# A cross attention that sums its exponentials on ScalarE and packs its values four heads at a time

## The edit

With the new flag `summed`, which stage 1 alone sets: each head's values have 32 columns, all used (`w` is 32, so `together` is 4 and a batch of two quads fills one bank, `c["fills"]` is 1). The 256 exponentials of a row are summed by ScalarE with `accum_out`, into 16 columns a batch (`c["SUM"]`, two buffers). The result is copied out once a batch, transposed in one group of four (`("ot", p, b, 1)`), and divided with one reciprocal and one product. The columns of ones and the waits for them are gone from this stage.

```diff
@@ -646,15 +646,18 @@
             for _ in range(k):
                 yield
 
-        def attend(p, nh, quads, kn, get, pt=None, by="VVAA", va=None):
-
-            w = 512 // nh
+        def attend(p, nh, quads, kn, get, pt=None, by="VVAA", va=None, summed=False):
+
+            w = 256 // nh if summed else 512 // nh
             c = dict(p=p, nh=nh, w=w, dh=256 // nh, quads=quads, kn=kn, ppb=len(quads), np=B * len(quads), by=by)
             c["SM"] = [get(512).rearrange("p (q k) -> p q k", q=2) for _ in range(8)]
             c["PT"] = [(pt or get)(512) for _ in range(8)]
-            c["VA"] = [(va or get)(1024).rearrange("p (k s) -> p k s", k=2) for _ in range(2)]
+            c["VA"] = [(va or get)(nh * w * 2).rearrange("p (k s) -> p k s", k=2) for _ in range(2)]
+            c["fills"], c["summed"] = nh * w // 256, summed
             c["MX"] = [sml[:, 2 * i:2 * i + 2] for i in range(8)]
             c["REC"] = [sml[:, 16 + 16 * i:16 + 16 * i + nh] for i in range(2)]
+            if summed:
+                c["REC"], c["SUM"] = sml[:, 16:32], [sml[:, 32 + 16 * i:48 + 16 * i] for i in range(2)]
             c["RT"] = Banks(marks, (4, 5, 7))
             return c
 
@@ -745,9 +748,9 @@
             b, j = divmod(n, c["ppb"])
             if j == 0:
                 waits(T, *v_ready(b))
-            half = c["ppb"] // 2
-            if n and j % half == 0:
-                waits(T, ("o", p, *((b, 0) if j else (b - 1, 1))))
+            per = c["ppb"] // c["fills"]
+            if n and j % per == 0:
+                waits(T, ("o", p, *divmod(n // per - 1, c["fills"])))
             waits(T, ("pt", p, n, 1), ("pt", p, n, 3))
             q0 = P if kn[0] < 256 else 0
             together = P // c["w"]
@@ -800,7 +803,7 @@
             copy(q, c["PT"][n % 2 * 4 + i][:, 0:w], bank("turn", p, n, i)[:, 0:w]).then_inc(*q.sig("pt", p, n, i))
 
         def attend_act(c, prep, post, extra=None):
-            p, kn, ppb = c["p"], c["kn"], c["ppb"]
+            p, kn, ppb, nh = c["p"], c["kn"], c["ppb"], c["nh"]
             side = Aside(c, prep, post, extra, late_act(c["p"]))
             for n in range(c["np"] + 2):
                 b, j = divmod(n, ppb)
@@ -814,8 +817,10 @@
                         A.wait_ge(*at("max", p, n, i))
                         s, mx = c["SM"][n % 2 * 4 + i], c["MX"][n % 2 * 4 + i]
                         for q in range(2):
-                            A.e.activation(s[:, q, 0:kn[q]], s[:, q, 0:kn[q]], ACT.Exp, bias=mx[:, q:q + 1],
-                                           scale=-1.0).then_inc(*(A.sig("exp", p, n, i) if q else A.step()))
+                            at_sum = nh * q + c["quads"][j][i]
+                            A.e.activation(s[:, q, 0:kn[q]], s[:, q, 0:kn[q]], ACT.Exp, bias=mx[:, q:q + 1], scale=-1.0,
+                                           accum_out=c["SUM"][b % 2][:, at_sum:at_sum + 1] if c["summed"] else None).then_inc(
+                                *(A.sig("exp", p, n, i) if q else A.step()))
                 side.move()
                 result_out(A, c, n - 2)
                 evac_pt(A, c, n, 0)
@@ -826,11 +831,11 @@
 
         def result_out(q, c, n):
 
-            p, half = c["p"], c["ppb"] // 2
+            p, per = c["p"], c["ppb"] // c["fills"]
             b, j = divmod(n, c["ppb"])
-            if n >= 0 and j % half == half - 1:
+            if n >= 0 and j % per == per - 1:
                 q.wait_ge(*at("val", p, n))
-                i = j // half
+                i = j // per
                 if b and i == 0:
                     waits(q, ("ot", p, b - 1, 1))
                 copy(q, c["OTs"][:, 512 * i:512 * i + 512], PS[6]).then_inc(*q.sig("o", p, b, i))
@@ -838,6 +843,16 @@
         def post_pe(c, b):
             p, OTs = c["p"], c["OTs"]
             yield from pause(2)
+            if c["summed"]:
+                waits(T, ("o", p, b, 0))
+                r, before = c["RT"].take(("ot", p, b, 1), ("ob", p, b, 1))
+                waits(T, *before)
+                for q in range(2):
+                    for t in range(2):
+                        m = T.e.transpose(PS[r][:, tok(2 * q + t)], OTs[:, t * 256 + q * P:t * 256 + q * P + P], ident)
+                m.then_inc(*T.sig("ot", p, b, 1))
+                yield from pause(2)
+                return
             waits(T, ("o", p, b, 0), ("o", p, b, 1))
             for q in range(2):
                 r, before = c["RT"].take(("ot", p, b, q), ("ob", p, b, q))
@@ -868,6 +883,15 @@
         def post_dve(c, b, *ob_free):
             p, nh, dh, OB = c["p"], c["nh"], c["dh"], c["OB"]
             waits(V, *ob_free)
+            if c["summed"]:
+                V.wait_ge(*at("ot", p, b, 1))
+                V.e.reciprocal(c["REC"], c["SUM"][b % 2]).then_inc(*V.step())
+                V.wait_ge(*V.last())
+                V.e.tensor_tensor(OB.rearrange("p q (h d) -> p (q h) d", d=dh),
+                                  bank("ot", p, b, 1).rearrange("p (h d) -> p h d", d=dh), bc(c["REC"], dh),
+                                  ALU.mult).then_inc(*V.sig("ob", p, b, 1))
+                yield from pause(2)
+                return
             for q in range(2):
                 V.wait_ge(*at("ot", p, b, q))
                 o = bank("ot", p, b, q).rearrange("p (h w) -> p h w", w=c["w"])
@@ -885,7 +909,7 @@
                 yield
 
         def ones_columns(c):
-            for i, va in enumerate(c["VA"]):
+            for i, va in enumerate(() if c["summed"] else c["VA"]):
                 v = va.rearrange("p k (h w) -> p k h w", w=c["w"])
                 G.e.memset(v[:, :, :, c["dh"]:c["w"]], 0.0).then_inc(*G.step())
                 G.wait_ge(*G.last())
@@ -902,7 +926,7 @@
         def shared_1():
             own, spare = scratch((6656, 7680), (12800, 13824), (14848, SCRN)), [RING[:, o:o + 512] for o in range(10752, 12288, 512)]
             c = attend(1, 8, [range(0, 4), range(4, 8)], [2 * P, 2 * P], scratch((0, 3072), (5632, 6656)),
-                       lambda n: spare.pop() if spare else own(n), "AAAA", scratch((3328, 5376)))
+                       lambda n: spare.pop() if spare else own(n), "AAAA", scratch((3328, 5376)), True)
             get = scratch((11776, 12800), (13824, 14848))
             c["KB"], c["QB"] = ([get(512).rearrange("p (k s) -> p k s", k=2) for _ in range(2)] for _ in range(2))
             c["mrow"], c["mcol"] = SCR[:, 7680:9728], sml[:, 200:216]
@@ -982,7 +1006,7 @@
 
         def early_1_dve(c, b, name):
             waits(V, ("mrow",), (name, b, 1))
-            if name == "vp":
+            if name == "vp" and not c["summed"]:
                 waits(V, ("ones", 1, b))
             for m in range(2):
                 src = bank(name, b)[:, m * 256:(m + 1) * 256]
@@ -1022,7 +1046,8 @@
                 yield from values_in(c, b, "vp", w["bv"], "vpc")
 
         def values_in(c, b, src, bias, name):
-            waits(V, ("ones", c["p"], b % 2))
+            if not c["summed"]:
+                waits(V, ("ones", c["p"], b % 2))
             if b >= 2:
                 waits(V, ("val", c["p"], last_quad(c, b - 2)))
             for k in range(2):
@@ -1296,7 +1321,7 @@
         def ctx_ready_pool(c):
             p = c["p"]
             ones_columns(c)
-            waits(G, (f"w{p}",), ("ones", p, 0), ("ones", p, 1))
+            waits(G, (f"w{p}",), *([] if c["summed"] else [("ones", p, 0), ("ones", p, 1)]))
             if p == 4:
                 waits(G, ("itok",))
                 G.e.tensor_copy(c["sf"], c["sq"]).then_inc(*G.step())
```

## What the kernel has to compute

```
src_trans = (src @ W_src.T + b_src) * src_mask          # 512 columns
tgt_trans = (tgt @ W_tgt.T + b_tgt) * tgt_mask          # 256 columns
src_key, src_val = split(src_trans, 2, axis=2)          # 8 heads of 32
scores = einsum('bthd,bshd->bhts', q, k) / sqrt(32)
scores = where(src_mask == 0, -inf, scores)
attn = softmax(scores, axis=-1)                         # 256 x 256 per head
tgt_update = einsum('bhts,bshd->bthd', attn, v)
x = x + concat([tgt, tgt_update], axis=2) @ W_out.T + b_out
```

## The kernel as it stood

| | |
|---|---|
| Time, median of 3 runs | 2337.86 us (2336.58 to 2340.95) |
| The profiled execution | 2337.4 us, span 2335.3 us |
| TensorE busy | 1972.2 us, 84% of the span |
| VectorE busy | 1494.3 us, 64% |
| ScalarE busy | 1078.4 us, 46% |
| GpSimd busy | 752.9 us, 32% |
| The chain that ended last, by engine | TensorE 60%, VectorE 20%, ScalarE 10% |

### Its profile

The page is one execution under the profiler, slowest core; times in us unless marked ns, Lnnn a source line. Parts: engine busy times, 40 slices in busy tenths (PEclk is TensorE's granted clock), DMA queues, the critical chain, the costliest instruction groups (busy, mean ns, idle before and its releaser), DMA issues.

```text
span 2335.3 us, 34887 instructions
## 1 busy us (share of the span) xinstructions
PE 1972.2 (84%) x11970; PEld 1349.9 (58%) x11970; DVE 1494.3 (64%) x4706; ACT 1078.4 (46%) x2641; POOL 752.9 (32%) x780
## 2 busy tenths in 40 slices
PE   4888888998999999787669999667788798988679
PEld 3554556776565554555435778556655456666546
DVE  7666536545565567787521777689777855777763
ACT  2333343555433332666511465668676323666332
POOL 3122134110222232225450365465443322021353
PEclk9999998999999999999779999888899989999899
DMA  6999702000100002101151355400230100000100
GB/s 242 333 337 326 236 1 86 19 19 1 59 1 1 1 1 88 47 19 50 45 215 51 109 145 156 161 0 1 75 121 12 37 1 17 2 1 2 39 0 37
DMA packets 40302, 180.63 MB, mean 77 GB/s; under 512 B 6816, under 2 KB 24352, under 8 KB 36992
## 3 DMA queue, kind: packets, MB, share of 16 engines
q1 hardware_dynamic: 32496, 157.30, 19.9%
q0 software_dynamic: 7632, 21.11, 2.6%
HBM read 155.19 MB, written 98.89 MB: 109 GB/s over the span
## 4 chain that ended last, share of the span: by engine, by line
PE 60%; DVE 20%; ACT 10%; issue 4%; POOL 3%; another core or an unknown queue 2%; DMA 0%; DVEq 0%; POOLq 0%; SPq 0%; ACTq 0%
PE ps L217 39%; PE ps L740 4%; ACT BIG L817 4%; PE ps L712 3%; PE ps L759 3%; PE ps L2008 2%; DVE BIG L780 2%; ACT BIG L292 2%; PE ps L282 2%; PE ps L2020 1%; DVE BIG L292 1%; DVE XN L273 1%; PE ps L846 1%; DVE SML L258 1%
## 5 line engine op out<-in xcount | busy, mean ns | idle before, releaser
L217 PE MATMUL ps<-BIG 128*128 128x256 f16 (+2 forms) x1616 | 337.4, 358 | 27.1 <-DVE BIG L2619 12.9
L817 ACT ACTIVATE BIG<-BIG,SML 128x256 f32<-128x256 f32 (+1 forms) x768 | 302.6, 482 | 21.0 <-DVE SML L780 20.8
L217 PEld LDWEIGHTS ps<-BIG 128*128 128x128 f16 (+1 forms) x1616 | 221.0, 138 | 121.4 <-issue 65.5
L292 ACT ACTIVATE BIG<-ps 128x512 f32<-128x512 f32 (+1 forms) x288 | 154.0, 569 | 239.3 <-PE ps L740 187.5
L740 PE MATMUL ps<-CST,BIG 128*128 128x128 f32 x1408 | 218.3, 291 | 54.5 <-ACT BIG L817 41.1
L740 PEld LDWEIGHTS ps<-CST,BIG 128*128 128x128 f32 x1408 | 162.7, 147 | 128.1 <-ACT BIG L817 88.5
L637 POOL TENSOR_TENSOR BIG<-BIG 128x512 f16<-128x512 f32 x120 | 142.3, 1187 | 276.9 <-ACT BIG L571 248.6
L217 PE MATMUL ps<-XN,BIG 128*128 128x512 f16 x864 | 203.0, 390 | 14.4 <-ACT BIG L548 5.5
L780 DVE CUSTOM_DVE_ANT_0 BIG<-ps,BIG 128x256 f32<-128x256 f32 x512 | 181.2, 420 | 33.1 <-PE ps L712 24.4
L221 POOL TENSOR_SCALAR SML<-SML 128x4 f32<-128x4 f32 (+1 forms) x96 | 25.8, 269 | 491.0 <-DVE SML L261 212.3
L217 PE MATMUL ps<-WA,XT 128*128 128x256 f32 (+2 forms) x576 | 143.2, 392 | 27.2 <-DVE X L2178 7.1
(11 more groups left out here) (413 smaller groups left out, 3834.7 us busy)
## 6 DMA issues: line engine op xcount, KB each, us to landing
slots<-in_zeros SPq DMA_DIRECT2D x28, 2640.0 KB, 64.2
WA<-slots SPq DMA_DIRECT2D x95, 132.0 KB
BIG<-in_l1e SPq DMA_DIRECT2D x2, 4224.0 KB
BIG<-spread SPq DMA_DIRECT2D x16, 512.0 KB, 6.0
BIG<-in_l0e SPq DMA_DIRECT2D x8, 768.0 KB, 8.1
BIG<-in_ctxT SPq DMA_DIRECT2D x8, 512.0 KB, 6.3
BIG<-in_ctxT SPq DMA_DIRECT2D x16, 256.0 KB, 3.1
BIG<-in_ctx SPq DMA_DIRECT2D x16, 256.0 KB, 3.4
```

Source lines behind the costliest of these rows:

```text
L217: m = T.e.matmul(ps, l, r, start=i == 0, stop=i == len(pairs) - 1)
L292: return q.e.activation(o, i, ACT.Copy) if q is A else q.e.tensor_copy(o, i)
L817: A.e.activation(s[:, q, 0:kn[q]], s[:, q, 0:kn[q]], ACT.Exp, bias=mx[:, q:q + 1], scale=-1.0).then_inc(*(A.sig("exp", p, n, i) if q else ...
```

## On the chip

Change in run time: -0.6%.

The changed kernel took 2323.79 us (median of 5 runs, 2321.32 to 2327.04) against 2337.86 (5 runs, 2333.99 to 2340.95): ratio 0.994, 95% interval 0.9923 to 0.9956. The prediction was 2324.6 within 2319.5 to 2331.0. The profiled execution has a span of 2323.1 us, 12.2 less than before. The functions moved down a few lines: scores L712 to L715, transposes L740 to L743, values L759 to L762, exponentials L817 to L821, result transposes L846 and L858 to L852 and L873, division L874 and L883 to L888 and L890, key copy L1017 to L1041.

The account below looks back on a forecast made before the run. TensorE alone was taken to bound stage 1; gains of 14.1 + 3.5 + 0.3 = 17.9 us, less 4.6 lost to waits, net 13.3, gave a median of 2324.6 us, range 2319.5 to 2331.0.

Parts of the forecast that it names:

- Value groups and transposes: Stage 1: 16 value groups from 1.88 to 1.00 us gain 14.1; eight dropped result-transpose groups of 0.44 gain 3.5.
- the forecast's 0.88: Stage 1: the gain forecast for one value group, 1.88 us falling to 1.00.
- Steps with a division: Stage 1: 0.88 + 0.44 us gained each, less 0.3 in step 6, 0.4 in step 8, 1.3 in step 10.
- the 0.3 forecast: Step 6: transposes already wait for VectorE's division, now longer, so 0.3 us of the gain is lost.
- TensorE's pause for the key copy: Step 10: chain runs through ScalarE's activation, VectorE's subtraction and the key copy, so the step's gain, 1.3 us, is lost.
- Start: Start of stage 1: ScalarE's sums delay the first exponentials and TensorE behind them, 1.1 us lost.
- the term for the last batches: End of stage 1: four value groups and two transposes bring 3.2 of their 4.4 us, 1.2 lost.
- or if the clock fell: Stage 1: sign that the forecast is wrong; the granted clock was expected still 1.00 from 412 us on.
- its other sign: Stage 1: the forecast is wrong if TensorE's idle time there grew by more than 5 us.
- slower rival: Stage 1: TensorE pauses more, mean clock falls below 0.915; at 0.87, 8 us slower, 2345.9 us; chance 0.05.
- Everything behind it unchanged: Behind stage 1: stage 2 starts some 13 us earlier and nothing after it changes.
- ScalarE binds: Stage 1: accumulator reads overlap nothing, 0.19 us each instead of 0.09; gain only 7.6, so 2330.3 us; chance 0.18.

Follow-up runs that it names:

- run with VectorE a turn later: The changed kernel with VectorE's 128x1024 subtraction for stage 2 one piece of side work later, behind the key copy: 2320.1 us, ratio 0.9936.
- filled kernel: The changed kernel with 56 idle transposes of the identity put in TensorE's pauses, results unread: 2319.24 us, ratio 0.9936; 2320.52 us in a second run.
- run without sums: The changed kernel with no accumulator on the exponentials and the division by a constant that GpSimd writes once: 2317.26 us, ratio 0.9929.
- last kernel: The changed kernel with both the 56 idle transposes and VectorE's stage 2 work one turn later: 2315.61 us, ratio 0.9929.
- run with sums alone: The kernel before, with the 128 exponentials of stage 1 also summed by ScalarE and the sums not read: 2338.34 us, ratio 1.0016.

## Afterwards

### Why the prediction was right, and where it was not

The time was right, in part by luck: stages 1 to 3 gave 7.8 of the 13.3 us, and 4.2 came from stages 4 and 5, of which the prediction said nothing. Of its working the part to step 14 was right and the last part was not.

- *Value groups and transposes.* 1.88 to 1.00 us a group, as forecast, and 0.44 a group of transposes. Fifteen of the sixteen value groups are on the chain of before, not all: in step 14 the chain is on ScalarE instead. The steps of the chain can be read one by one, from scores to scores, in the timelines of PE. Odd steps from 3 to 13 gained 0.87 or 0.88 us each, the forecast's 0.88. Steps with a division: step 4 1.22, step 6 1.01, step 8 0.63, step 10 0.22, step 12 1.31. The forecast's terms were 1.32 less at most 0.1 for steps 4 and 12, less 0.3 or 0.4 for step 6, less 0.4 or 0.5 for step 8, and nothing left in step 10. Step 8 lost 0.2 or 0.3 more than that: TensorE waited 0.25 us for the division there (473.40), beside the wait for the key copy.
- *Waits.* In step 6 the transposes wait 0.88 us for the division, 0.57 before: the 0.3 forecast. In step 10 TensorE's pause for the key copy took up almost all that the step saved, as forecast, and the run with VectorE a turn later shows that it was this pause.
- *Start.* Forecast 1.1 us, measured 1.57 at the scores of step 2, of which 0.97 came back in step 2, so 0.6 remain. Counted from the first exponential, eight transposes began 0.9 us later (405.05 - 398.97 before, 406.27 - 399.27 after) and took 2.10 us instead of 1.45. The 0.65 belong to the clock, 0.66 from 406 to 411 in both kernels: in before the transposes were nearly done when it fell.
- *To step 14* the terms make 12 x 0.88 + 5 x 0.44 - 1.1 - 0.4 - 0.3 - 0.3 - 1.3 = 9.4 us; measured 9.9.
- *The last batches.* This is the step that failed. The rest of the 13.3, 3.9 us (3.2 of it the term for the last batches), should have come here, and 0.44 came. First, the prediction missed that the clock would fall in this part. From the scores of step 14 to the last projections before took 37.82 us (555.67 to 593.49), after 37.93, and the filled kernel, at the full clock, 34.72: the falls cost after 3.2 us. Second, the term was too large even at the full clock. Before had lost 0.46 of its 37.82 to a fall of its own (transposes at 591.71: 1.09 us, in the filled kernel 0.63), so the gain at the full clock is 2.6 us and not 3.9. The run without sums took 33.38 us for the same part, so 1.3 us went to the sums, in TensorE's waits for ScalarE. By its own sign ("or if the clock fell") the prediction was wrong here; TensorE's idle time, its other sign, grew by 3.5 us (8.9 of 170 us before, 12.4 of 158 after), under the 5. It had the clock as its slower rival, priced for the stage as a whole, with a mean clock under 0.915 as its condition; the mean was 0.99, so that rival did not decide, but a mean over the stage hid places of some 5 us.
- *Behind the stage.* "Everything behind it unchanged" was wrong by 2.6 us in stages 2 and 3. Both parts are the clock's: behind one pause in stage 2, and at the start and near the end of stage 3.
- *Rivals.* "ScalarE binds" fell for the stage: reads of 0.19 us cost 0.09 each (4.04 against 3.30 for eight exponentials), and the copies still wait for TensorE. In the last batches TensorE does wait for ScalarE, 1.3 us more than without the sums. The range's upper end, 2331.0, is 0.7 above the 2330.3 that the terms of this rival make. The Trainium skill, "TensorEngine Tiling (Array Packing)", section "PSUM Bottleneck", warns of the emptying of PSUM behind tiled matmuls; the 55.8 us of idle time ahead of ScalarE's copies say that it was not the limit here; the two late copies of the last batches come behind longer exponentials (0.80 and 1.06 us of waiting, 0.36 and 0.32 without the sums).

On the clock, the rows show that it fell behind pauses of TensorE in the last batches, and that work in these pauses kept it up there, in two executions of the filled kernel; in the last kernel, with the same fills, it fell once at another place. The Trainium skill, "TensorE: Matmul & The Clock Gate", section "HAM oscillation — how this bites in real kernels", says that waits between stretches of matmuls can drop the clock each time, and advises arranging the work so that TensorE stays warm. Its waits are for transfers and longer than the 1.88 us (ahead of 545.41) and 1.23 us (ahead of 567.99) of pause here. The filled kernel agrees that it pays to keep TensorE at work, with 4.8 us in stage 1 and 3.1 in stages 1 and 2.

What stays open: why the same pauses held the clock in two executions of before and not in the third, and in the run without sums, so a pause alone does not decide; and stages 4 and 5, 542.7 to 554.3 us with the same code in all executions (542.7 in the run with sums alone, whose stage 1 is the longest). The 4.2 us of the span that the prediction did not have can't be given to the change.

### What to carry to other kernels

A price read from the very form in another stage of the same kernel held (1.00 us a value group in both), and walking the chain step by step told which steps keep their gain and which give it to a pause. But an engine whose work is made shorter waits more, and TensorE can lose its clock by it: ask of each pause on TensorE's chain what the clock does behind it, by stretches of a few microseconds and not by a mean over the stage. Where a pause can't be removed, idle matmuls in it can be cheaper than the pause alone, and what they give can partly be taken back in the next stage, so the measure is the whole time.

### What the runs showed of the hardware that was not expected

- Added work made a stage faster: 56 idle transposes, 4.8 us less in stage 1, the same to 0.01 us in two executions, and 3.1 us less with stage 2 counted in. In the whole time this is not shown.
- Stage 2 took 276.2, 277.9 or 279.6 us in every execution, in steps of 1.7, by how often the clock was down ahead of its end: at 0.50 from 731 to 734 us in before; from 649 to 652 and from 724 to 727 in after; from 587 to 590, 645 to 648 and 720 to 723 in the filled kernel.
- The same code differed by up to 11.6 us in stages 4 and 5 (542.7 to 554.3) between executions, more than the change gained in stage 1.
